# DLRM inference on one core: the last 128 rows of every fourth block fetched row by row from SyncE's queue, the other 408 tiles gathered by GpSimd

## What was changed

Tile 12 (the last 128 of the 1664 rows) of blocks 3, 7, 11, ..., 31, eight tiles in all, is no longer gathered by GpSimd. SyncE fetches its 128 rows by 128 DMAs of 512 bytes each, whose source offset in bytes stands in a register; sixteen registers are loaded from SBUF at a time. The offsets of all 1024 such rows are worked out once, by four VectorE instructions on one partition, from a new input. The rows land in a tile of its own, `direct`, with two halves that the turns (four blocks each) use in alternation. TensorE waits for all rows of a turn (`s_direct`) before it transposes the tile. The loops of GpSimd, TensorE and SyncE now run over turns or pairs of turns; the order of TensorE's work is the same.

```diff
+ROW_BYTES = 4 * P
+LOAD = 16
+    TURNS = PAIRS // 2
+        direct = sb("direct", [P, 2, EMB])
+        table_bytes = emb.rearrange("f v d -> (f v d)").bitcast(U8)
     sp.dma_start(index_sb[:, HEAD:], index[:, HEAD:]).then_inc(s_index, 16)
+    sp.dma_start(direct_sb[:], direct_index).then_inc(s_direct_in, 16)
...
+            def sixteen_rows(t, half, g, reuse):
+                with ExitStack() as held:
+                    at_regs = [held.enter_context(sp.register(f"direct_at{half}_{reuse}_{g + k}")) for k in range(LOAD)]
+                    sp.load(at_regs, direct_at[:, bass.ds(t * P + g, LOAD)])
+                    for k in range(LOAD):
+                        at = sp.snap(at_regs[k], donate=True, min_val=0, max_val=(FIELDS * VOCAB - 1) * ROW_BYTES)
+                        sp.dma_start(direct[g + k:g + k + 1, half, :].bitcast(U8),
+                                     table_bytes[bass.ds(at, ROW_BYTES)].rearrange("(a n) -> a n", a=1)
+                                     ).then_inc(s_direct, 16)
+            def direct_rows(t, half, reuse):
+                if reuse:
+                    sp.wait_ge(s_trans, NT * 4 * (t - 1))
+                    sp.nop(nofuse=True)
+                for g in range(0, P, LOAD):
+                    sixteen_rows(t, half, g, reuse)
+                sp.wait_ge(s_direct, 16 * P * (t + 1))
+                sp.nop(nofuse=True)
+            sp.wait_ge(s_direct_at, 1)
+            direct_rows(0, 0, False)
+            direct_rows(1, 1, False)
+            with sp.Fori(1, TURNS // 2) as u:
+                direct_rows(2 * u, 0, True)
+                direct_rows(2 * u + 1, 1, True)
...
-            def gather_block(b, par, reuse):
+            def gather_block(b, par, reuse, tiles=GATHERS):
...
-                for k in range(GATHERS):
+                for k in range(tiles):
...
-            with pool.Fori(1, PAIRS) as i:
-                gather_block(2 * i, 0, True)
-                gather_block(2 * i + 1, 1, True)
+            gather_block(2, 0, True)
+            gather_block(3, 1, True, GATHERS - 1)
+            with pool.Fori(1, TURNS) as t:
+                gather_block(4 * t, 0, True)
+                gather_block(4 * t + 1, 1, True)
+                gather_block(4 * t + 2, 0, True)
+                gather_block(4 * t + 3, 1, True, GATHERS - 1)
...
+            def direct_addresses():      # VectorE: wrap, clip, times 512, plus the offset of the table
+                dve.wait_ge(s_direct_in, 16)
+                idx = direct_sb[:, TURNS * P:]
+                nc.vector.tensor_scalar(direct_wrap[:], idx, 0.0, float(VOCAB), ALU.is_lt, ALU.mult).then_inc(s_direct_math, 1)
+                ...
+                nc.vector.tensor_tensor(out=direct_at[:], in0=direct_bytes[:], in1=direct_sb[:, 0:TURNS * P],
+                                        op=ALU.add).then_inc(s_direct_at, 1)
...
             nc.vector.memset(tw1_pair[:], 0.0).then_inc(s_pair_zero, 1)
+            direct_addresses()
...
                 for k in range(k0, k1):
+                    to = t_bank[c % 2][:, (k - k0) * P:(k - k0 + 1) * P]
+                    if (par, k) != (1, GATHERS - 1):
+                        pe.wait_ge(s_gather[par][k], 16 * (2 * turn + 1 + odd))
+                        last = nc.tensor.transpose(to, gathered[:, par, k, :], ident[:])
+                    elif not odd:
+                        pe.wait_ge(s_gather[par][k], 16 * (turn + 1))
+                        last = nc.tensor.transpose(to, gathered[:, par, k, :], ident[:])
+                    else:
+                        pe.wait_ge(s_direct, 16 * P * (turn + 1))
+                        last = nc.tensor.transpose(to, direct[:, half, :], ident[:])
...
-            pair(1, second=True)
-            with pe.Fori(2, PAIRS - 1) as i:
-                pair(i)
-            pair(PAIRS - 1, last=True)
+            pair(0, 0, True, second=True)
+            with pe.Fori(0, TURNS // 2 - 1) as u:
+                for turn, half in ((2 * u + 1, 1), (2 * u + 2, 0)):
+                    pair(turn, half, False)
+                    pair(turn, half, True)
+            pair(TURNS - 1, 1, False)
+            pair(TURNS - 1, 1, True, last=True)
```

More of the change, by code:

```diff
@@ L8 @@
 U32 = mybir.dt.uint32
+U8 = mybir.dt.uint8
 ALU = mybir.AluOpType
@@ L17, with dlrm_kernel @@
 BANK = 512
-def dlrm_kernel(nc, xT, index, emb, bw1, bb1, bw2, bb2, tw1, tb1, tw2, tb2, tw3, tb3, out):
+ROW_BYTES = 4 * P
+LOAD = 16
+def dlrm_kernel(nc, xT, index, direct_index, emb, bw1, bb1, bw2, bb2, tw1, tb1, tw2, tb2, tw3, tb3, out):
     DENSE, SAMPLES = xT.shape
@@ L111, in dlrm_kernel @@
         gathered = sb("gathered", [P, 2, GATHERS, EMB])
+        direct_sb = sb("direct_sb", [1, 2 * TURNS * P], I32)
+        direct_wrap = sb("direct_wrap", [1, TURNS * P])
+        direct_low = sb("direct_low", [1, TURNS * P])
+        direct_bytes = sb("direct_bytes", [1, TURNS * P])
+        direct_at = sb("direct_at", [1, TURNS * P], I32)
+        direct = sb("direct", [P, 2, EMB])
         vecs = sb("vecs", [P, 2, BLOCK, QUAD])
@@ L145, in dlrm_kernel @@
         s_gather = [[sem(f"s_gather{p}_{k}") for k in range(GATHERS)] for p in range(2)]
+        s_direct_in = sem("s_direct_in")
+        s_direct_math = sem("s_direct_math")
+        s_direct_at = sem("s_direct_at")
+        s_direct = sem("s_direct")
         s_trans = sem("s_trans")
@@ L320, in table_rows @@
                                                in1=index_sb[:, 0:GATHERS], op0=ALU.max, op1=ALU.add).then_inc(s_rows, 1)
+            def direct_addresses():
+                dve.wait_ge(s_direct_in, 16)
+                idx = direct_sb[:, TURNS * P:]
+                nc.vector.tensor_scalar(direct_wrap[:], idx, 0.0, float(VOCAB), ALU.is_lt,
+                                        ALU.mult).then_inc(s_direct_math, 1)
+                dve.wait_ge(s_direct_math, 1)
+                nc.vector.scalar_tensor_tensor(out=direct_low[:], in0=idx, scalar=float(VOCAB - 1),
+                                               in1=direct_wrap[:], op0=ALU.min, op1=ALU.add).then_inc(s_direct_math, 1)
+                dve.wait_ge(s_direct_math, 2)
+                nc.vector.tensor_scalar(direct_bytes[:], direct_low[:], 0.0, float(ROW_BYTES), ALU.max,
+                                        ALU.mult).then_inc(s_direct_math, 1)
+                dve.wait_ge(s_direct_math, 3)
+                nc.vector.tensor_tensor(out=direct_at[:], in0=direct_bytes[:], in1=direct_sb[:, 0:TURNS * P],
+                                        op=ALU.add).then_inc(s_direct_at, 1)
             def hidden_relu(i):
@@ L409, in bottom_layer, with transposes @@
                 last.then_inc(s_bot_sum, 1)
-            def transposes(b, par, c, turn, first):
+            def transposes(b, par, c, turn, half, odd, first):
                 if c >= 2:
@@ L419, in transposes @@
                 for k in range(k0, k1):
-                    pe.wait_ge(s_gather[par][k], 16 * (turn + 1))
-                    last = nc.tensor.transpose(t_bank[c % 2][:, (k - k0) * P:(k - k0 + 1) * P],
-                                               gathered[:, par, k, :], ident[:])
+                    to = t_bank[c % 2][:, (k - k0) * P:(k - k0 + 1) * P]
[8 more added lines that the diff above has]
+                        last = nc.tensor.transpose(to, direct[:, half, :], ident[:])
                 last.then_inc(s_trans, 1)
@@ L466, in layer3, with pair @@
                                  start=True, stop=True).then_inc(s_top3_sum, 1)
-            def pair(i, first=False, second=False, last=False):
-                transposes(2 * i, 0, 0, i, first)
+            def pair(turn, half, odd, first=False, second=False, last=False):
+                i = 2 * turn + odd
+                transposes(2 * i, 0, 0, turn, half, odd, first)
                 if not first:
@@ L473, in pair @@
                     products(2 * i - 1, 1, 4, first)
-                transposes(2 * i, 0, 1, i, first)
+                transposes(2 * i, 0, 1, turn, half, odd, first)
                 if not first:
@@ L477, in pair @@
                 bottom_layer(i)
-                transposes(2 * i, 0, 2, i, first)
+                transposes(2 * i, 0, 2, turn, half, odd, first)
                 if not first:
@@ L482, in pair @@
                 products(2 * i, 0, 1, first)
-                transposes(2 * i, 0, 3, i, first)
+                transposes(2 * i, 0, 3, turn, half, odd, first)
                 if not first:
@@ L486, in pair @@
                 products(2 * i, 0, 2, first)
-                transposes(2 * i + 1, 1, 0, i, False)
+                transposes(2 * i + 1, 1, 0, turn, half, odd, False)
                 products(2 * i, 0, 3, first)
@@ L495, in pair @@
                     for c in range(1, NT):
-                        transposes(2 * i + 1, 1, c, i, False)
+                        transposes(2 * i + 1, 1, c, turn, half, odd, False)
                         products(2 * i + 1, 1, c, False)
@@ L507, in _ @@
             pe.wait_ge(s_pad_zero, 3)
```

(12 more changed lines are left out.)

## The computation

```python
h = relu(dense_x @ bw1 + bb1)
x_bottom = relu(h @ bw2 + bb2)                     # 2048 x 128
sparse_embs = emb_tables[field_idx, sparse_x]      # 2048 x 26 x 128; indices clipped
combined = concatenate([x_bottom[:, None], sparse_embs], 1)     # 27 vectors a sample
interactions = einsum('bfd,bgd->bfg', combined, combined)
x_final = concatenate([x_bottom, interactions[:, rows, cols]])  # rows, cols: above the diagonal
t = relu(x_final @ tw1 + tb1)
t = relu(t @ tw2 + tb2)
return sigmoid(t @ tw3 + tb3)
```

## Baseline

| | |
|---|---|
| median of 3 runs | 543.92 us (543.51 to 544.51) |
| the profiled execution, its span | 542.9 us |
| GpSimd (POOL) busy | 397.2 us, 73% |
| TensorE (PE) busy | 393.2 us, 72% |
| ScalarE (ACT) busy | 325.4 us, 60% |
| VectorE (DVE) busy | 289.5 us, 53% |
| granted clock of TensorE, mean | 0.671 of full speed |
| DMA, mean | 53 GB/s |

### Its profile

How to read it: one execution, slowest core, us unless ns; L and a number is a source line. 1 busy time by engine, 2 the same in 40 slices (tenths; PEclk the granted TensorE clock), 3 DMA queues, 4 the chain that set the end, 5 groups by cost and what they waited for, 6 DMA issues and landing times.

```text
span 542.9 us, 8674 instructions
## 1 busy us (share of the span) xinstructions
PE 393.2 (72%) x1888; PEld 313.4 (58%) x1888; DVE 289.5 (53%) x1461; ACT 325.4 (60%) x1618; POOL 397.2 (73%) x423
## 2 busy tenths in 40 slices
PE   1667769686787777868687777786768776787756
PEld 1556557564665656647575656665557564665554
DVE  3264755546475454755546474454755546475443
ACT  1365765647666464765647576565766647576563
POOL 7777777777777777777777777777777777777750
PEclk9975857567576765768566685757757576576855
DMA  3211111111111111112111111111111111111110
GB/s 79 84 53 52 53 56 53 54 53 51 51 53 53 53 53 53 49 53 53 53 53 53 51 50 53 53 53 53 53 50 51 53 53 53 53 53 49 53 46 0
DMA packets 15172, 28.51 MB, mean 53 GB/s; under 512 B 7836, under 2 KB 8365, under 8 KB 15138
## 3 DMA queue, kind: packets, MB, share of 16 engines
q0 software_dynamic: 13312, 27.29, 17.9%
q1 hardware_dynamic: 1850, 1.11, 0.8%
HBM read 28.01 MB, written 0.01 MB: 52 GB/s over the span
## 4 chain that ended last, share of the span: by engine, by line
POOL 61%; issue 28%; ACT 3%; DMA 3%; PE 3%; DVE 1%; POOLq 0%
POOL gathered L233 61%; DMA gathered<-in_emb,rows 3%; ACT dots L257 3%; PE p_bank L438 2%; DVE dots L350 1%; PE top_bank L452 1%; ACT vecs L249 1%; PE t_bank L421 0%; DMA index_sb<-in_index 0%; DVE wrap L314 0%; POOLq L239 0%; PE top_bank L460 0%; PE top_bank L465 0%; ACT prob L262 0%; DVE clipped L316 0%
## 5 line engine op out<-in xcount | busy, mean ns | idle before, releaser
L233 POOL DMA_INDIRECT gathered<-in_emb,rows x416 | 393.7, 946 | 127.2 <-issue 126.3
L350 DVE COPY dots<-p_bank 26x28 f32<-26x28 f32 (+3 forms) x1280 | 240.8, 188 | 140.2 <-PE p_bank L438 122.3
L257 ACT COPY dots<-p_bank 26x28 f32<-26x28 f32 (+3 forms) x1280 | 243.3, 190 | 67.1 <-PE p_bank L438 51.7
L421 PE MATMUL t_bank<-ident,gathered 128*128 128x128 f32 x416 | 148.1, 394 | 133.0 <-DMA gathered<-in_emb,rows 131.6
L438 PE MATMUL p_bank<-vecs 128*128 128x104 f32 x1024 | 192.7, 352 | 6.8 <-ACT vecs L249 4.5
L421 PEld LDWEIGHTS t_bank<-ident,gathered 128*128 128x128 f32 x416 | 73.9, 185 | 194.8 <-DMA gathered<-in_emb,rows 189.6
L438 PEld LDWEIGHTS p_bank<-vecs 128*128 128x128 f32 x1024 | 175.1, 259 | 16.7 <-issue 8.4
L249 ACT COPY vecs<-t_bank 128x494 f32<-128x494 f32 (+3 forms) x320 | 76.7, 304 | 135.9 <-PE t_bank L421 134.7
L452 PE MATMUL top_bank<-dots,tw_pair 128*128 128x128 f32 x224 | 49.5, 412 | 1.4 <-ACT dots L257 1.4
L452 PEld LDWEIGHTS top_bank<-dots,tw_pair 128*128 128x128 f32 x224 | 48.6, 326 | 1.7 <-DVE dots L350 1.7
L337 DVE TENSOR_SCALAR top<-top_bank,tb_sb 128x128 f32<-128x128 f32 x16 | 5.6, 351 | 73.8 <-PE top_bank L452 73.8
(11 more groups left out here) (20 smaller groups left out, 37.2 us busy)
## 6 DMA issues: line engine op xcount, KB each, us to landing
gathered<-in_emb,rows POOLq DMA_INDIRECT x416, 2.5
tw_pair<-tw_tri SPq DMA_DIRECT2D x3, 91.0 KB
index_sb<-in_index SPq DMA_DIRECT2D x1, 195.0 KB, 2.6
bw_sb<-in_bw SPq DMA_DIRECT2D x1, 128.0 KB
xT_sb<-in_xT SPq DMA_DIRECT2D x1, 104.0 KB
tw_pair<-tw_tri SPq DMA_DIRECT2D x1, 65.0 KB
tw_dense<-in_tw SPq DMA_DIRECT2D x1, 64.0 KB
bb_sb<-in_bb SPq DMA_DIRECT2D x3, 0.5 KB
```

What stands on the lines that cost most here:

```text
L233: nc.gpsimd.indirect_dma_start(gathered[:, par, k, :], None, table, bass.IndirectOffsetOnAxis(rows[:, par, k:k + 1], 0)).then_inc(s_gather ...
L257: last = nc.scalar.copy(to, at)
L350: last = nc.vector.tensor_copy(to, at)
L421: last = nc.tensor.transpose(t_bank[c % 2][:, (k - k0) * P:(k - k0 + 1) * P], gathered[:, par, k, :], ident[:])
```

## Expected

GpSimd's gathers, one every 1.25 us, were taken to bound the kernel. Seven fewer gave 543.9 - 8.75 = 535.2 us, and a little lost at the start made 535.5 us, range 532.5 to 585 us.

## Timing with the edit

Faster: a run takes 1.3% less time than it did.

The changed kernel takes 536.99 us (median of 4 runs, 536.94 to 537.1) against 544.21 us (543.51 to 545.03) for the kernel before. The ratio is 0.9867, 95% interval 0.9855 to 0.988: faster by 1.3%, or 7.2 us.

The account below looks back on a forecast made before the run.

Parts of the forecast that it names:

- The pace: GpSimd's gathers, one every 1.25 us and 65 us per four blocks, set the time; TensorE can follow faster tiles.
- Seven gathers count, not eight: Seven removed gathers lie before the chain of waits leaves GpSimd at 506.75 us: 8.75 us gained, at most 10 with the eighth.
- The price of a row: On SyncE's queue, a row with its register was estimated at 0.43 us, so a turn takes 55 us of the 65.
- The last turn: SyncE's final group of direct rows was forecast to land near 462 us.
- The first direct tile: It lands at about 77 us where TensorE wants it at 67; GpSimd's two blocks of lead absorb those 10 us.
- The margin: SyncE's 1024 rows must issue before about 515 us, so a row may cost 0.48 us, register loads and waits included.
- strongest way to slower: At 0.55 us a row SyncE paces, last tile at 585 us, kernel about 600 us; chance of slower overall 0.40.
- a little lost at the start: An allowance at the kernel's start, with no cause given, that moved the sum from 535.2 to 535.5 us.

## Looking back

### Why the prediction was right, but for one term

**The pace, right.** The prediction said that GpSimd's gathers, one every 1.25 us with no wait between them, set the pace, and that TensorE follows. After the change the start of each block runs ahead of the kernel before by a further 1.28 us on the mean at every fourth block and hardly moves at the others. With GpSimd gathering all 416 tiles again, and the new loops, the address instructions and SyncE's fetches kept, the kernel took 545.32 us against 543.24 us before the change. So the main cause of the 7.2 us is the gathers that GpSimd no longer makes. TensorE did follow: it still waited 125.5 us for gathered tiles, against 131.6 us before. TensorE's higher mean clock (0.698 against 0.671) isn't the cause: GpSimd, which waits for nothing but its own issue, is 7.39 us ahead when it comes to block 31, and only 0.3 us of the 7.7 us that the span lost are left for anything else. Nor does a higher clock by itself make the kernel fast: a variant that loads four registers at a time ran at 0.720 and took 550.26 us.

**Seven gathers count, not eight, right.** The prediction counted nothing for the eighth gather because the chain of waits that ends last leaves GpSimd in block 30, before it. With the tile of block 31 given back to GpSimd the last gather started 1.29 us later and the span was 535.3 us against 535.2 us (536.42 us, ratio 0.9873 in place of 0.9867).

**The price of a row, right, in part by luck.** The prediction took 0.43 us for a row with its register; it is 0.42 us (1024 rows from 23.86 to 455.4 us). That 0.43 us had no working behind it: it was chosen between the 0.29 us at which SyncE's small loads at the start follow each other and the 0.44 to 0.59 us of its single loads. In fact a row's DMA takes 0.225 us, rows follow each other every 0.32 us, and the load of sixteen registers is 1.14 us, 0.07 us a row. The last turn was put at 462 us and went out at 455.4 us.

**The first direct tile, right in time and not in how late.** It was to land at 77 us, 10 us after TensorE wanted it, and the two blocks that GpSimd runs ahead were to absorb that. TensorE transposed it at 76.0 us, but had waited only 1.4 us, since the gathered tiles before it came as late as 72 us in any case. So the change as made hardly tested those 10 us. The variants did: with eight registers to a load the tile was transposed at 79.4 us and GpSimd lost nothing; with four it was 86.4 us, and GpSimd's next block but one came 5.0 us late.

**The margin, right in kind.** The prediction's strongest way to slower was that SyncE becomes the pace when a row costs more than about 0.48 us, and with 0.55 us a row it gave about 600 us, which lies outside its own range of 532.5 to 585 us. With four registers to a load a row cost 0.50 us (1024 rows from 22.80 to 534.9 us), the chain was SyncE's for 76%, and the kernel took 550.26 us, slower than before the change. With eight to a load it cost 0.45 us and nothing was lost (536.21 us). The change as made has at most 0.08 us a row to spare.

**The term that was missed.** The sum gave "a little lost at the start", 0.3 us, without a cause beside it. The loss is 1.6 us and has another cause: the four VectorE instructions that work out the addresses, in all 3.7 us between 9.3 and 13.1 us. The prediction gave them no term at all. They made two of GpSimd's gathers take 1.89 and 1.65 us in place of 0.95, and GpSimd is the engine that sets the end, so every later gather moved by the same time. Without those instructions (SyncE then fetched as many rows, the first of each table) both gathers took 0.95 us and the kernel took 534.49 us, 0.9839 of the time before in place of 0.9867. With seven gathers at 1.25 us the sum is then 8.75 - 1.64 = 7.1 us, and 7.2 us were measured; the prediction had 535.5 us for a measured 536.99 us.

The Trainium skill, "SBUF — State Buffer", section "Who interferes with whom", says that VectorE in a mode that uses two ports, which `tensor_scalar` can enter, and GpSimd lock each other out of a shared port pair, and that an instruction with two SBUF inputs contends with a GpSimd instruction that reads SBUF. The traces agree with the first in part. With only two `tensor_scalar` of 0.62 and 0.68 us left, a gather took 2.08 us and ended 0.83 us behind the first of them, as the long gather of the changed kernel ended 0.82 us behind the same instruction. But the changed kernel's second `tensor_scalar`, of 0.68 us, ran wholly inside a gather that took 0.96 us, so if it was in that mode it locked nobody out. For the second rule they are consistent and no more: the gather of 1.65 us ran beside the 1.21 us addition of two SBUF inputs and ended 0.84 us behind it, and it was gone when the addition was left out. The other instruction with two SBUF inputs was still running when the long gather beside it ended. By that page DMAs from SyncE's queue are not touched by this; no row here shows a single fetch's landing, so that stays with the page.

### What to carry to other kernels

When one engine issues gathers back to back, each tile moved off it is worth its full period, up to the block from which another engine sets the end; a queue with nothing to do can carry single rows if its price per row, register loads included, times the rows of a turn stays below the pacing engine's turn. Here 128 rows at 0.42 us, with a turn of 64 us, were inside it by a sixth, and four registers to a load in place of sixteen used that up. Count what the change adds on every engine against the pacing engine too: an instruction on an idle VectorE need not be free while GpSimd gathers: here two of four cost 1.6 us.

### What the runs showed of the hardware that was not expected

- A DMA of 512 bytes with its source offset in a register takes SyncE's queue 0.225 us and a register move of 0.029 us; one starts every 0.32 us. SyncE's small loads at the start, whose offsets are fixed, follow each other every 0.29 us, and its single ones take up to 0.59 us. A fetched row makes two packets: the hardware queue went from 1850 to 3900 packets for 1024 rows and one load more.
- Loading registers from SBUF took 0.465 us for four, 0.692 us for eight and 1.139 us for sixteen: about 0.24 us and 0.056 us for each register.
- The first `tensor_scalar` of the addresses (1024 elements on one partition, 0.62 us) goes with a long gather in all six traces that hold it, and the gather ends 0.81 to 0.83 us behind it. VectorE's other work, 289.5 us before the change, left every gather but the very first at 0.96 us or less.
- The hardware queue's packets took 1.2% of the DMA engines' span in place of 0.8%, and the median gather still landed 2.5 us after its issue. The packets of the gathers took 19.0% of that span in place of 17.9%, although there were fewer of them (13,056 in place of 13,312).
